# Transformer layer on eight cores: feed-forward weights through a bf16 copy in DRAM, in a ring of four blocks on the sync engine's queue

**Profile.** How to read it: one execution, slowest core, us unless ns; L and a number is a source line. 1 busy time by engine, 2 the same in 40 slices (tenths; PEclk the granted TensorE clock), 3 DMA queues, 4 the chain that set the end, 5 groups by cost and what they waited for, 6 DMA issues and landing times.

```text
span 3249.6 us, 33097 instructions; the slowest of 8 cores (3230.6 to 3249.6 us)
## 1 busy us (share of the span) xinstructions
PE 2596.7 (80%) x10664; PEld 910.5 (28%) x10664; DVE 1070.7 (33%) x1554; ACT 1584.7 (49%) x1816; POOL 64.6 (2%) x122
## 2 busy tenths in 40 slices
PE   5567888788873799998848878887888773989989
PEld 1111222122221344343313322222222221434334
DVE  4543444444423021120243334444444431112110
ACT  2248999899910303202212259993999601231310
POOL 0000000000000000000000000000000000000000
PEclk9657999799986999999969989998999896999999
DMA  4000000000016624324001110001000028442531
GB/s 117 0 5 3 5 4 4 3 4 5 4 18 102 114 39 86 59 46 78 1 13 27 22 25 5 4 4 28 4 4 5 8 33 146 87 88 55 108 75 49
DMA packets 36257, 120.96 MB, mean 37 GB/s; under 512 B 7936, under 2 KB 12032, under 8 KB 26880
## 3 DMA queue, kind: packets, MB, share of 16 engines
q0 software_dynamic: 20832, 97.53, 17.7%
q1 hardware_dynamic: 12384, 12.93, 1.4%
q10 hardware_dynamic: 2880, 8.39, 0.7%
HBM read 203.50 MB, written 8.39 MB: 65 GB/s over the span
## 4 chain that ended last, share of the span: by engine, by line
PE 60%; ACT 15%; DVE 9%; DMA 6%; issue 6%; another core or an unknown queue 3%; ACTq 0%; DVEq 0%; SPq 0%; POOLq 0%; POOL 0%
ACT POOL L465 13%; PE PS_A L612 6%; PE PS_A L406 5%; PE PS_B L612 5%; DMA POOL<-w_h 5%; PE PS_C L419 3%; PE PS_A L624 3%; PE PS_E L624 3%; PE PS_B L624 3%; PE PS_D L624 3%; PE PS_D L419 3%; PE PS_C L421 2%; PE PS_E L421 2%; PE PS_A L870 2%
## 5 line engine op out<-in xcount | busy, mean ns | idle before, releaser
L465 ACT ACTIVATE POOL<-PS_A,ebias 128x1024 bf16<-128x1024 f32 x512 | 571.2, 1116 | 73.4 <-PE PS_A L408 24.1
L465 ACT ACTIVATE POOL<-PS_B,ebias 128x1024 bf16<-128x1024 f32 x512 | 571.2, 1116 | 20.7 <-PE PS_C L421 7.9
L612 PE MATMUL PS_A<-BIG,POOL 128*128 128x512 bf16 x1024 | 258.1, 398 | 168.2 <-DMA POOL<-w_h 150.7
L658 ACT ACTIVATE BIG<-PS_A,bcols 128x512 bf16<-128x512 f32 x128 | 88.2, 689 | 544.8 <-PE PS_A L612 544.7
L406 PE MATMUL PS_A<-BIG,POOL 64*128 64x512 bf16 x512 | 195.3, 381 | 102.9 <-ACT POOL L465 98.5
L612 PE MATMUL PS_B<-BIG,POOL 128*128 128x512 bf16 x1024 | 247.1, 385 | 0.0
L406 PE MATMUL PS_B<-BIG,POOL 64*128 64x512 bf16 x512 | 195.2, 381 | 61.7 <-ACT POOL L465 57.4
L495 DVE RECIPROCAL PF<-SCR 33x512 f32<-33x512 f32 x64 | 214.1, 3345 | 72.1 <-DMA SCR<-PF 72.1
L419 PE MATMUL PS_D<-POOL 128*65 128x512 bf16 x512 | 206.9, 404 | 6.1 <-ACT POOL L465 6.1
L419 PE MATMUL PS_C<-POOL 128*65 128x512 bf16 x512 | 211.3, 413 | 0.0
L408 PE MATMUL PS_A<-BIG,POOL 64*128 64x512 bf16 x512 | 200.6, 392 | 0.0
(11 more groups left out here) (169 smaller groups left out, 3181.2 us busy)
## 6 DMA issues: line engine op xcount, KB each, us to landing
POOL<-w_h POOLq DMA_DIRECT2D x64, 1024.0 KB, 8.8
POOL<-w_h POOLq DMA_DIRECT2D x2, 8192.0 KB, 57.6
X<-xT SPq DMA_DIRECT2D x4, 1024.0 KB, 15.7
X<-xT ACTq DMA_DIRECT2D x4, 1024.0 KB, 12.1
BIG<-POOL SPq DMA_DIRECT2D x64, 64.0 KB, 1.9
POOL<-wqkv_kv POOLq DMA_DIRECT2D x16, 256.0 KB, 4.3
POOL<-wqkv_q POOLq DMA_DIRECT2D x16, 256.0 KB, 3.9
yT<-X SPq DMA_DIRECT2D x16, 256.0 KB, 2.4
```

What stands on the lines that cost most here:

```text
L465: act.activation(pool(psb_off + (s % 2) * 1024, 1024), AB[s % 2][:, :], AF.Exp, bias=ebias[:, c:c + 1], scale=0.125).then_inc(A.e, 1)
L612: t = pe.matmul(up_bank(uc), pool(w + dc * 512 + j * 128, 128), h_of(ts, dc), start=(dc == 0), stop=(dc == NCH - 1))
L658: act.activation(BIG1[:, uc * 512:uc * 512 + 512], up_bank(uc), AF.Gelu, bias=b_col(48, uc)).then_inc(F.ge, 1)
```

**Old kernel.**

| what | value |
|---|---|
| time, median of 3 runs | 3301.44 us |
| the three runs | 3240.31, 3301.44, 3490.99 us |
| profiled execution: time | 3250.62 us |
| profiled execution: span, slowest core | 3249.6 us |
| TensorE matmul busy | 2596.7 us (80%) |
| ScalarE busy | 1584.7 us (49%) |
| VectorE busy | 1070.7 us (33%) |
| software DMA queue (q0) | 97.53 MB, 17.7% of 16 engines |
| HBM read, written | 203.50 MB, 8.39 MB |

**Task.**

```python
x = z                                   # 8 x 2048 x 1024, f32
x = x + attn_a(layernorm(x))            # 16 heads of 64; q, k, v through a 64-wide latent
x = x + ffn(layernorm(x))
x = x + attn_b(layernorm(x))            # 16 heads of 64; one 1024 x 3072 projection
x = x + ffn(layernorm(x))               # the same w1, b1, w2, b2 as above

def ffn(x):
    h = gelu(x @ w1 + b1)               # w1 is 1024 x 4096, f32
    return h @ w2 + b2                  # w2 is 4096 x 1024, f32
```

**Patch.** w1 and w2 are copied at the start of the kernel by GpSimd's queue, converted to bf16, into internal DRAM tensors. Both feed-forward stages load from there. The sync engine issues the loads: w1 in blocks of 512 KB into a ring of four slots in the same SBUF area, w2 in four pieces behind the first four blocks of w1. The stores of the output, which the sync and scalar engines shared, are all issued by the scalar engine. The w1 input is packed in 16 blocks instead of 8 on the host.

```diff
@@ -70,11 +70,13 @@
     wqkv_kv = nc.dram_tensor("wqkv_kv", [8, 2, 128, 1024], F32, kind="ExternalInput").ap()
     wqkv_q = nc.dram_tensor("wqkv_q", [8, 128, 1024], F32, kind="ExternalInput").ap()
     wproj_h = nc.dram_tensor("wproj_h", [8, 128, 1024], F32, kind="ExternalInput").ap()
-    w1_h = nc.dram_tensor("w1_h", [8, 128, 4096], F32, kind="ExternalInput").ap()
+    w1_h = nc.dram_tensor("w1_h", [16, 128, 2048], F32, kind="ExternalInput").ap()
     w2_h = nc.dram_tensor("w2_h", [128, 32768], F32, kind="ExternalInput").ap()
     biascols = nc.dram_tensor("biascols", [128, 80], F32, kind="ExternalInput").ap()
     identb_d = nc.dram_tensor("identb", [128, 128], BF16, kind="ExternalInput").ap()
     yT = nc.dram_tensor("yT", [D, T], F32, kind="ExternalOutput").ap()
+    w1_b = nc.dram_tensor("w1_b", [16, 128, 2048], BF16, kind="Internal").ap()
+    w2_b = nc.dram_tensor("w2_b", [4, 128, 8192], BF16, kind="Internal").ap()
 
     with ExitStack() as ctx:
         def sbt(nm, shp, dt):
@@ -126,6 +128,8 @@
         s_cdma = sem("const_loaded")
         s_x = [sem("x_loaded%d" % c) for c in range(NCH)]
         s_aw = sem("attn_a_weights")
+        s_w1b = sem("w1_copied")
+        s_w2b = sem("w2_copied")
 
         class LNSems:
             def __init__(self, tag):
@@ -171,7 +175,7 @@
         class FfnSems:
             def __init__(self, tag):
                 self.w2 = sem("w2_loaded_" + tag)
-                self.w1 = [sem("w1_%d_%s" % (i, tag)) for i in range(2)]
+                self.w1 = [sem("w1_%d_%s" % (i, tag)) for i in range(4)]
                 self.xb = sem("fxb_dve_" + tag)
                 self.sq = sem("fsq_act_" + tag)
                 self.st = sem("fst_mm_" + tag)
@@ -599,23 +603,24 @@
                         pe_f_stats(pe, F, ts + 1)
                     if ts + 1 < NTS and uc == 28:
                         pe_f_bcast(pe, F, ts + 1)
-                    g, j = uc // 4, uc % 4
-                    pe.wait_ge(F.w1[g % 2], 64 * ts + 16 * (g // 2) + 16)
+                    g, j = uc // 2, uc % 2
+                    if j == 0:
+                        pe.wait_ge(F.w1[g % 4], 64 * ts + 16 * (g // 4) + 16)
                     if uc == 0:
                         pe.wait_ge(F.ap, 16 * ts + 16)
                     if uc < 4 and ts:
                         pe.wait_ge(F.de, NCH * ts - 4 + uc + 1)
                     if n >= 4:
                         pe.wait_ge(F.ge, n - 3)
-                    w = OF_W1 + (g % 2) * 4096
+                    w = OF_W1 + (g % 4) * 2048
                     for dc in range(NCH):
-                        t = pe.matmul(up_bank(uc), pool(w + dc * 512 + j * 128, 128),
+                        t = pe.matmul(up_bank(uc), pool(w + dc * 256 + j * 128, 128),
                                       h_of(ts, dc), start=(dc == 0),
                                       stop=(dc == NCH - 1))
                     t.then_inc(F.up, 1)
                 pe.wait_ge(F.ge, NUC * ts + NUC)
                 if ts == 0:
-                    pe.wait_ge(F.w2, 16)
+                    pe.wait_ge(F.w2, 64)
                 for fo in range(NCH):
                     n = NCH * ts + fo
                     if n >= 4:
@@ -658,11 +663,11 @@
                     act.activation(BIG1[:, uc * 512:uc * 512 + 512], up_bank(uc),
                                    AF.Gelu, bias=b_col(48, uc)).then_inc(F.ge, 1)
                 if store:
-                    for fo in range(1, NCH, 2):
+                    for fo in range(NCH):
                         act.wait_ge(F.de, NCH * ts + fo + 1)
                         act.dma_start(yT[fo * 128:fo * 128 + 128,
                                          ts * QW:ts * QW + QW],
-                                      xcol(ts, fo)).then_inc(F.yo[1], 16)
+                                      xcol(ts, fo)).then_inc(F.yo[fo % 2], 16)
 
         def dve_f_copy(dve, F, ts, c):
             if c >= 2:
@@ -712,25 +717,21 @@
                     if nxt:
                         dve_f_apply(dve, F, ts + 1, fo)
 
-        def sp_store(sp, F):
+        def sp_ffn(sp, F):
+            sp.wait_ge(s_w1b, 16 * 16)
             for ts in range(NTS):
-                for fo in range(0, NCH, 2):
-                    sp.wait_ge(F.de, NCH * ts + fo + 1)
-                    sp.dma_start(yT[fo * 128:fo * 128 + 128, ts * QW:ts * QW + QW],
-                                 xcol(ts, fo)).then_inc(F.yo[0], 16)
-
-        def gp_ffn(gp, F):
-            gp.dma_start(pool(OF_W2, 32768), w2_h,
-                         max_dma_last_dim=8192).then_inc(F.w2, 16)
-            for ts in range(NTS):
-                for g in range(8):
-                    k = 4 * ts + g // 2
-                    if k:
-                        m = ts * 8 + g - 2
-                        gp.wait_ge(F.up, 4 * m + 4)
-                        gp.wait_ge(F.w1[g % 2], 16 * k)
-                    gp.dma_start(pool(OF_W1 + (g % 2) * 4096, 4096),
-                                 w1_h[g]).then_inc(F.w1[g % 2], 16)
+                for g in range(16):
+                    n = 16 * ts + g
+                    if n >= 4:
+                        sp.wait_ge(F.up, 2 * (n - 4) + 2)
+                        sp.wait_ge(F.w1[g % 4], 16 * (n // 4))
+                    sp.dma_start(pool(OF_W1 + (g % 4) * 2048, 2048),
+                                 w1_b[g]).then_inc(F.w1[g % 4], 16)
+                    if n == 3:
+                        sp.wait_ge(s_w2b, 16 * 4)
+                        for k in range(4):
+                            sp.dma_start(pool(OF_W2 + k * 8192, 8192),
+                                         w2_b[k]).then_inc(F.w2, 16)
 
 
         def after_attn(eng, A):
@@ -748,8 +749,11 @@
                 sp.dma_start(X[:, c * T:(c + 1) * T],
                              xT[c * 128:(c + 1) * 128, :]).then_inc(s_x[c], 16)
             sp_pairs(sp, AT["a"], OA_BNC)
+            after_attn(sp, AT["a"])
+            sp_ffn(sp, FF[1])
             sp_pairs(sp, AT["b"], OB_BNC)
-            sp_store(sp, FF[2])
+            after_attn(sp, AT["b"])
+            sp_ffn(sp, FF[2])
             sp.wait_ge(FF[2].yo[0], 16 * 16)
             sp.wait_ge(FF[2].yo[1], 16 * 16)
 
@@ -758,11 +762,14 @@
             gp.dma_start(pool(OA_WVV, 1024), wvv_d).then_inc(s_aw, 16)
             gp.dma_start(pool(OA_FCQK, 1024), fcqk_d).then_inc(s_aw, 16)
             gp.dma_start(pool(OA_FCVV, 1024), fcvv_d).then_inc(s_aw, 16)
+            for g in range(16):
+                gp.dma_start(w1_b[g], w1_h[g]).then_inc(s_w1b, 16)
+            for k in range(4):
+                gp.dma_start(w2_b[k], w2_h[:, k * 8192:k * 8192 + 8192]).then_inc(s_w2b, 16)
             A = AT["a"]
             gp.wait_ge(A.tr, 4 * NPAIR)
             gp_proj(gp, A, fco_h, OA_FCO)
             after_attn(gp, A)
-            gp_ffn(gp, FF[1])
             after_ffn(gp, FF[1])
             A = AT["b"]
             gp.wait_ge(LN[3].dv, 19 * NTS)
@@ -785,7 +792,6 @@
             gp.wait_ge(A.tr, 4 * NPAIR)
             gp_proj(gp, A, wproj_h, OB_WPROJ)
             after_attn(gp, A)
-            gp_ffn(gp, FF[2])
 
         def pe_program(pe):
             pe.wait_ge(s_const, 5)
@@ -1054,7 +1060,7 @@
     shared["wproj_h"] = np.ascontiguousarray(
         w_proj.reshape(8, 128, 8, 128).transpose(2, 1, 0, 3).reshape(8, 128, 1024))
     shared["w1_h"] = np.ascontiguousarray(
-        np.stack([_pack_col_tiles(w1[:, g * 512:(g + 1) * 512]) for g in range(8)]))
+        np.stack([_pack_col_tiles(w1[:, g * 256:(g + 1) * 256]) for g in range(16)]))
     shared["w2_h"] = np.ascontiguousarray(
         w2.reshape(32, 128, 8, 128).transpose(1, 0, 2, 3).reshape(128, 32768))
     bc = np.zeros((128, 80), f)
```

**Effect.** The kernel now needs 1.2% less time.

| | before | after |
|---|---|---|
| undisturbed runs | 3240.31, 3235.49 us | 3200.16, 3200.81, 3199.23 us |
| median of all four | 3270.88 us | 3200.48 us |
| ratio | | 0.9883, 95% interval 0.9854 to 0.9912 |

The medians mix in runs in which a die ran at a lower clock; the ratio leaves those out. The kernel became 1.2% faster, 38 us by the undisturbed runs, where 135 us were forecast and 70 at the least: 3200 lies above the range of 3065 to 3180.

What follows compares the result with a forecast made beforehand. TensorE, waiting for weights in both feed-forward stages, was taken to set the pace there. From the profiled 3250, less 60, less 100, plus 12, is 3102 us; 3115 was said for a possibly lower clock, range 3065 to 3180.

Steps and rivals of the forecast that it cites:

- the overlap of the copies with the x loads: Kernel start: the copies (32 MB read, 16 MB written per core) run beside the x loads, charged 12 us.
- the copies starve x: Kernel start: copies hold back x, and also attention's small transfers; part of a case of about 3290 us.
- way to no gain: Copies starve x and attention's small transfers, w2 lands as slowly as before: about 3290 us; within 2% 0.10, slower 0.03.
- the weight waits go, and cost more than their idle time: Up-projections: 150.7 us idle for weights; after a wait eight matmuls take 3.52 us, against 1.73 in a down-projection group.
- 160 us to be won: Up-projections of both feed-forward stages: 50 us won in each first one, 60 us in the six later ones.
- the forecast wait of 6 us for the fifth w1 block behind w2: Each first up-projection: 10 MB in one queue takes about 34 us, started 14 us ahead; about 6 us of wait stays.
- attention hides the rest: After the x loads the copies hide behind attention, long before the first feed-forward stage near 1000 us; no further charge.
- the stores cost nothing that shows: Output stores all on one queue cost nothing, since a group of down-projections takes 6.9 us per store.
- denser matmuls may be granted less clock: Whole kernel: matmuls with fewer waits may get less clock, so the sum of 3102 was raised to 3115 us.

**Why the prediction was wrong.**

**The main cause.** The kernel ended at 3200 us and not at 3115 because copying the feed-forward weights to bf16 at the start made the input x arrive 89 us late: the first layernorm's statistics were broadcast at 136.7 us, against 47.7 before, and TensorE waited 86.5 us for x where it had waited 2.9. Issued after x had landed, the same copies cost nothing that can be seen, and the kernel took 3109.97 us, 4.2% less than the kernel before. The sum of the forecast, taken with what the traces showed, comes out: 3250, less 139 in place of 160, plus 89 in place of 12, is 3200.

**The step that failed: the overlap of the copies with the x loads.** The prediction said that they "run beside the x loads" and charged 12 us, without working that price out from a row; it measured 89. The prediction did name "the copies starve x", but only inside its way to no gain, with two more conditions that didn't come. Two things raised the price. First, ScalarE issues half of x only after its wait for VectorE's memsets, at 19.8 us, and GpSimd had put all 20 copies on its queue by 13.6 us. With these chunks issued at once the delay was 13 us and the time 3126.67 us: about what was charged. Second, the w1 copies are contiguous on both sides and travel as 16 pieces of 32 KB each, as worked out from the queue's packet counts. With only the DRAM rows padded, so that a piece is 4 KB, the delay was 23 us and the time 3135.34 us. Late issue and large pieces together gave 89 us; taking away either one left 13 to 26 (both at once wasn't tried). In the kernel before, with the copies added and unused, the piece size alone moved the landing of ScalarE's chunks from 26.3 to 67.8 us. The Trainium skill, "DMA: Bandwidth & Descriptors", section "Queues, rings and completion order", says that each DMA engine takes turns between queue rows by whole packets; by that rule large packets of one queue slow another that has small ones, and the traces agree in direction (67.7 us against 25.2). In size they don't. An estimate by equal turns, from the bytes written per piece, gives x with its pieces of 8 KB a fifth of the bytes beside pieces of 32 KB and two thirds beside pieces of 4 KB. ScalarE's four chunks, 4.2 MB, were 28% of what moved from 20 to 124 us (146 GB/s), and with the padded rows 54% of what moved from 20 to 58 us (206 GB/s). Whether the packets that the profile counts are the packets of that rule, no run shows.

**Right: the weight waits go, and cost more than their idle time.** The up-projections had waited 150.7 us in all for weights; after the change none of it is left. Their waits for VectorE rose from 15.6 to 41.2 us, so 125 us of idle time went while 139 us were won. The other 14 are an estimate of what slower matmuls behind the waits had cost.

**Right in the main, a little high: 160 us to be won.** 139 us were won by the profiled executions, 127 by the undisturbed runs. Of the two first up-projections 100 us were forecast and 89 came; of the six others 60, with the remainder at 50. Inside the first, two errors stand against each other: the forecast wait of 6 us for the fifth w1 block behind w2 didn't occur, but TensorE waits 12.8 us for VectorE to normalise the first token block, which the long weight wait had hidden (the trace of before showed it only as start times, not as a wait). That the wait for w2 didn't occur is in part luck. The forecast reckoned the loads to start 14 us ahead of the matmuls; they were issued from 1089.1 us on, 28 us ahead of the first matmul at 1116.8, because the wait for VectorE came between, and the slowest of them landed 31.5 us after its issue.

**Right: attention hides the rest, and the stores cost nothing that shows.** From the first broadcast to the first feed-forward stage 963.5 us passed, against 964.0, with the DMA engines fully busy until about 180 us. A store lands in 2.5 us beside down-projection groups of 6.9 us; no run changed the stores alone.

**Wrong: "denser matmuls may be granted less clock", for which 13 us were added.** The mean granted clock was 0.916 on the slowest core, against 0.911, and in the two feed-forward stages 0.96 and 0.97, against 0.93 and 0.94.

**What made the gain.** With the ring of four and w1 ahead of w2, but f32 weights, no copy and GpSimd's queue as before, the kernel took 3175.09 us, about half of the gain: all later weight waits went, and one wait of 26 to 28 us stayed in each first up-projection. The other half came with the bf16 copies loaded on the sync engine's queue; of these two, halved bytes and the other queue, neither was tried alone.

**What to carry to other kernels.**

Work moved to the start of a kernel, to be hidden behind what follows, can delay the loads with which it starts. Here bulk copies that waited for those loads were free, and one group of waits gave 90 us. Before charging a share of bandwidth, look at when each queue issues and how large its pieces are, bytes over packets: here a queue that had its backlog in first, in large pieces, left the late chunks of the input 28% of the bytes. A long wait hides shorter ones beside it, so what it is worth is its length less the next dependency's; here a wait of 51.8 us for weights hid one of 12.8 us for VectorE.

**What the runs showed of the hardware.**

- A contiguous 512 KB copy from DRAM to DRAM on the software queue counted 16 packets of 32 KB written, and the same copy with padded rows 128 of 4 KB (worked out from totals of 8576 against 10368 packets). The median landing time of 1 MB chunks of x on ScalarE's queue followed: 67.7 against 25.2 us.
- The copies alone, with f32 read and bf16 written in DRAM, kept the DMA engines at a share of 1.01 and wrote 111 GB/s (140 to 180 us of the kernel with the late copies). The load of w2 in the kernel before, f32 to bf16 into SBUF, wrote 8192 KB in 57.6 us, about 146 GB/s.
- DMA engines at a share of 0.95 to 1.01 from 60 to 180 us slowed neither TensorE nor VectorE measurably: the layernorm's four broadcasts took 61.5 us from first to last with the copies under them (47.4 to 108.9) and without (47.7 to 109.1).
